# Router experts: the gate's product with its sigmoid is made by ScalarE straight from PSUM, and limited afterwards on VectorE

## The chip, the cores and the metric

The kernel runs on one core of one Trainium2 chip. The metric is the device time of one execution in microseconds (us), taken as the median over several executions. A profile of one execution lies beside it.

## The reference

Six blocks, each followed by a layer norm, act on an array of 4 x 256 tokens by 256 features: attention with a triangular solve, token-routed experts, router experts, retention, a recurrence, and a small mixture at the end. The change lies in the third block, the router experts, which computes

```python
gate_up = einsum('th,ehd->etd', x, gate_up_proj) + gate_up_proj_bias[:, None, :]   # 16 experts, 1024 tokens
gate, up = gate_up[..., ::2], gate_up[..., 1::2]
gate = minimum(gate, 7.0)
up = clip(up, -7.0, 7.0)
glu = gate * sigmoid(gate * 1.702)
out = einsum('etd,edh->eth', (up + 1.0) * glu, down_proj) + down_proj_bias[:, None, :]
out = (out * router_scores.T[:, :, None]).sum(axis=0)
```

Every expert is computed for every token; the score is zero where the router did not choose it.

## The kernel before

All of it is written by hand: each engine has its own instruction stream, and the streams meet at semaphores only. The function `layer0_experts_by_router_in` walks over 16 experts. The float32 products are made of float32r pieces: each operand is split into a `high` part (a rounding cast on ScalarE) and a `rest` part (the difference), and three matmuls (high x high, high x rest, rest x high) take the place of one.

One expert has four **units** n = 0..3: half of the tokens (n // 2, 512 of them) by half of the hidden features (n % 2, 128 of them). Below, a name with a number in brackets is that of the unit.

- TensorE: `project(n)` (L1377) makes 12 matmuls of 512 columns into two PSUM banks, first six for the gate (`gate_psum`), then six for `up` (`up_psum`). It waits until VectorE has read `up` of the unit two before, which used the same banks. `down(x, e, k)` (L1390), for four pairs of token tiles k, makes 12 matmuls of 256 columns each from `hid_high` and `hid_rest`. Its order is project(0) of expert x, the four downs of expert x-1, then project(1), (2), (3). A down with k < 2 waits for `rest(0)` and `rest(1)`, one with k >= 2 for `rest(2)` and `rest(3)`.
- VectorE: `take(n)` copies gate plus bias, limited, from PSUM (L1233), and `up` plus bias from PSUM (L1237). `combine(n)` (L1244) makes `hid` out of `up` and `gs`. `rest(n)` (L1251) makes `hid_rest` as `hid` less `hid_high`. `accumulate` (L1258) adds the down product times the score, eight instructions per expert. `stage` copies the next expert's bias and score. The order of one expert is combine(3) and rest(2) of the expert before, take(0), rest(3) and the accumulates of the expert before, take(1), combine(0), take(2), combine(1), rest(0), stage, take(3), combine(2), rest(1).
- ScalarE: the sigmoid of `gate` (L1160), the cast `hid_high` (L1154, called high(n) below), and the cast `w_high` of the next expert's weights in three parts (L1139). Its order is sigmoid(n), high(n-1), w_high part n; high(3) of the expert before stands in front of sigmoid(0).
- GpSimd: the product `gs` = gate times sigmoid (L1328), and `w_rest` in three parts (L1319), each after its `w_high`.
- The DMA queue of SyncE loads the weights two experts ahead; a load waits until `w_rest` has been made from the buffer's former content.

The buffers `gate`, `sig`, `gs`, `up` and `hid` have two halves each, for even and odd units.

Of the kernel before, what the change touches and what calls it, by code (L numbers as in the profile page):

```python
# [14 lines left out]
ACT = mybir.ActivationFunctionType  # L15
# [6 lines left out]
P = 128  # L22
# [1043 lines left out]
def layer0_experts_by_router_in(nc, io, consts, bank, g, sb, sem, dram):  # L1066


    E, F, K_TOP, ALPHA, LIMIT = 16, 256, 4, 1.702, 7.0
    NT = NB * TB  # L1070
    HT = NB * T // 2
    ident, xn, xt, neg_half, passed = (g[n] for n in ("ident", "xn", "xt", "neg_half", "passed"))
# [5 lines left out]
    top = sb("top", [P, NT, 8])  # L1078
    count = sb("count", [P, NT])
    score = sb("score", [P, E, NT])  # L1080
# [4 lines left out]
    w_high, w_rest = sb("w_high", [P, 2, 3, 2 * F], F32R), sb("w_rest", [P, 2, 3, 2 * F], F32R)  # L1085
    hid_high, hid_rest = sb("hid_high", [P, 2, NB * T], F32R), sb("hid_rest", [P, 2, NB * T], F32R)
    bias2, score2 = sb("bias2", [P, 2, 4]), sb("score2", [P, 2, NT])
    gate, sig, gs, up = (sb(n, [P, 2, HT]) for n in ("gate", "sig", "gs", "up"))
    hid = sb("hid", [P, 2, HT])
    norm = Norm(nc, g, sb, bank(6), 2)  # L1090
    stats, mv, rstd = sb("norm_stats", [P, NT, 6]), sb("norm_mv", [P, NT, 2]), sb("norm_rstd", [P, NT])
    rt_psum, rt_s, lg_psum, score_s, st_psum, st_s, bd_psum = (
        sem(n) for n in ("rt_psum", "rt_s", "lg_psum", "score_s", "st_psum", "st_s", "bd_psum"))
    gate_psum, up_psum, gate_s, sig_s, gs_s, up_s, hid_s, down_psum, acc_s = (
        sem(n) for n in ("gate_psum", "up_psum", "gate_s", "sig_s", "gs_s", "up_s", "hid_s", "down_psum", "acc_s"))
    route_s, stage_s, link_s = sem("route_s"), sem("stage_s"), sem("link_s")
    x_high_s, x_rest_s, w_high_s, w_rest_s, hid_high_s, hid_rest_s = (
        sem(n) for n in ("x_high_s", "x_rest_s", "w_high_s", "w_rest_s", "hid_high_s", "hid_rest_s"))
    UNITS = 4
# [20 lines left out]
    with nc.Block() as block:  # L1120
# [7 lines left out]

        @block.scalar
        def _(act):  # L1130
            nc.scalar.copy(x_high[:], xt[:]).then_inc(x_high_s, 1)

            def high_weights(x, e, part):
                if part == 0:
                    act.wait_ge(w_in[e], (x - e) * 16 + 32)
                    if type(x) is not int or x > 1:
                        act.wait_ge(down_psum, x * 4 + 4)
                    apart(act, passed)
                nc.scalar.copy(split(w_high, e, part), raw(e, part)).then_inc(w_high_s, 1)  # L1139

            for part in range(3):
                high_weights(0, 0, part)
            act.wait_ge(rt_psum, 1)
            nc.scalar.copy(rwt[:].rearrange("p k e -> p (k e)"), bank(0)[:, 0:CC * E]).then_inc(rt_s, 1)
            nc.scalar.copy(gubt[:].rearrange("p e n -> p n e"), bank(0)[:, CC * E:(CC + 4) * E].rearrange("p (n e) -> p n e", e=E)).then_inc(rt_s, 1)
            act.wait_ge(route_s, 9)
            nc.scalar.activation(eq[:], cum[:], ACT.Exp).then_inc(score_s, 1)

            def expert(x, e, first, last):
                def high(x, n):  # L1150
                    half, w = n // 2, n % 2
                    act.wait_ge(hid_s, x * UNITS + n + 3)
                    apart(act, passed)
                    nc.scalar.copy(hid_high[:, w, half * HT:half * HT + HT], hid[:, n % 2]).then_inc(hid_high_s, 1)  # L1154

                for n in range(UNITS):
                    if not n and not first:
                        high(x - 1, UNITS - 1)
                    act.wait_ge(gate_s, x * UNITS + n + 1)
                    nc.scalar.activation(sig[:, n % 2], gate[:, n % 2], ACT.Sigmoid, scale=ALPHA).then_inc(sig_s, 1)  # L1160
                    if n:
                        high(x, n - 1)
                    if n < 3 and not last:
                        high_weights(x + 1, 1 - e, n)
                    if first and n == 1:
                        act.wait_ge(st_psum, 1)
                        nc.scalar.copy(score_t[:], bank(4, 2)[0:E, :]).then_inc(st_s, 1)
                if last:
                    high(x, UNITS - 1)

            each_expert(act, expert)
            for b in range(NB):
                act.wait_ge(norm.turn_s, norm.before + b + 2)
                nc.scalar.copy(xt[:, :, b * T:b * T + T], bank(4 + b).rearrange("p (c t) -> p c t", c=CC)).then_inc(norm.xt_s, 1)

        @block.vector
        def _(dve):
            n = [0]
# [4 lines left out]
                dve.wait_ge(route_s, n[0])  # L1183

            dve.sem_inc(up_s, 2)
            dve.sem_inc(hid_s, 2)
            dve.sem_inc(hid_rest_s, 2)
            dve.wait_ge(x_high_s, 1)
# [40 lines left out]
            def expert(x, e, first, last):  # L1229
                def take(n):  # L1230
                    w = n % 2
                    dve.wait_ge(gate_psum, x * UNITS + n + 1)
                    nc.vector.tensor_scalar(gate[:, n % 2], bank(2 * (n % 2)), bias2[:, e, w:w + 1], LIMIT, ALU.add, ALU.min).then_inc(gate_s, 1)  # L1233
                    dve.wait_ge(hid_s, x * UNITS + n + 1)
                    dve.wait_ge(up_psum, x * UNITS + n + 1)

                    nc.vector.tensor_scalar(up[:, n % 2], bank(2 * (n % 2) + 1), bias2[:, e, 2 + w:3 + w], 1.0 - LIMIT, ALU.add,  # L1237
                                            ALU.max).then_inc(up_s, 1)

                def combine(x, n):  # L1240
                    dve.wait_ge(up_s, x * UNITS + n + 3)
                    dve.wait_ge(hid_rest_s, x * UNITS + n + 1)
                    dve.wait_ge(gs_s, x * UNITS + n + 1)
                    nc.vector.scalar_tensor_tensor(out=hid[:, n % 2], in0=up[:, n % 2], scalar=1.0 + LIMIT,  # L1244
                                                   in1=gs[:, n % 2], op0=ALU.min, op1=ALU.mult).then_inc(hid_s, 1)

                def rest(x, n):
                    half, w = n // 2, n % 2
                    part = slice(half * HT, half * HT + HT)
                    dve.wait_ge(hid_high_s, x * UNITS + n + 1)  # L1250
                    nc.vector.tensor_tensor(hid_rest[:, w, part], hid[:, n % 2], hid_high[:, w, part].bitcast(F32),  # L1251
                                            ALU.subtract).then_inc(hid_rest_s, 1)

                def accumulate(x, e, k):
                    dve.wait_ge(down_psum, x * 4 + k + 9)
                    dve.wait_ge(acc_s, x * 4 + k + 1)
                    for t in range(TB):
                        add = nc.vector.scalar_tensor_tensor(out=acc[:, k, t, :], in0=bank(4 + k)[:, t * C:t * C + C],  # L1258
                                                             scalar=score2[:, e, 2 * k + t:2 * k + t + 1], in1=acc[:, k, t, :],
                                                             op0=ALU.mult, op1=ALU.add)  # L1260
                    add.then_inc(acc_s, 1)

                def finish(x, e):

                    rest(x, 3)
                    for k in range(4):
                        accumulate(x, e, k)

                dve.wait_ge(stage_s, x * 2 + 2)
                if not first:  # L1270
                    combine(x - 1, 3)
                    rest(x - 1, 2)
                take(0)
                if not first:
                    finish(x - 1, 1 - e)
                take(1)
                combine(x, 0)
                if first:

                    dve.wait_ge(bd_psum, 1)  # L1280
                    nc.vector.tensor_tensor(acc[:].rearrange("p b t c -> p (b t c)"), bank(4, 4),
                                            xn[:].rearrange("p b t c -> p (b t c)"), ALU.add).then_inc(acc_s, 4)
                take(2)
                combine(x, 1)
                rest(x, 0)
                if not last:
                    stage(x + 1, 1 - e)
                take(3)
                combine(x, 2)
                rest(x, 1)  # L1290
                if last:
                    combine(x, 3)
                    rest(x, 2)
                    finish(x, e)
# [14 lines left out]
            for b in range(NB):  # L1309
                for t in range(TB):  # L1310
                    n = TB * b + t
# [4 lines left out]
        def _(pool):  # L1316
# [6 lines left out]
                rest_weights(0, 0, part)  # L1323

            def expert(x, e, first, last):
                for n in range(UNITS):
                    pool.wait_ge(sig_s, x * UNITS + n + 1)
                    nc.gpsimd.tensor_tensor(gs[:, n % 2], gate[:, n % 2], sig[:, n % 2], ALU.mult).then_inc(gs_s, 1)  # L1328
                    if n != 2 and not last:
                        rest_weights(x + 1, 1 - e, min(n, 2))  # L1330

            each_expert(pool, expert)
            pool.wait_ge(norm.var_s, norm.before + NB)
# [3 lines left out]
        def _(pe):  # L1337
# [3 lines left out]
            for n in range(4):  # L1341
                w, kind = n % 2, n // 2
# [25 lines left out]
            def expert(x, e, first, last):  # L1368
                def project(n):
                    half, w = n // 2, n % 2  # L1370
                    part = slice(half * HT, half * HT + HT)
                    pe.wait_ge(up_s, x * UNITS + n + 1)
                    for kind, done in ((0, gate_psum), (1, up_psum)):
                        col = slice(kind * F + w * P, kind * F + w * P + P)
# [630 lines left out]
```

## Time and profile before

| | |
|---|---|
| median of 3 runs | 1190.35 us (1190.09 to 1195.19) |
| span of the profiled execution, first to last instruction | 1184.7 us |
| profiled execution's own time | not given beside its span; the median stands 5.65 us above the span |
| router experts' stage in the span | about 550 to 911 us |

An engine's busy time is the sum of its instructions' durations. A wait is the idle time before an instruction, put down to what released it. Small differences of times on one engine come from pipelining: an instruction can start a little before the former one has ended.

### The profile page before, as it was taken

Reading aid. Unit: us, or ns where it says so; the run is one execution under the profiler, and the core shown is the slowest. Engines: PE = TensorE matmul, PEld = TensorE weight load, DVE = VectorE, ACT = ScalarE, POOL = GpSimd, SP = SyncE. Lnnn points to the kernel's source line nnn. Section 1 sums busy time; section 2 is a strip of 40 time slices with the busy share of each in tenths; the row PEclk is TensorE's granted clock in tenths of the full one; section 3 lists DMA queues with packets and bytes.
Section 4 is the critical chain, followed back from the end, with each engine's and each line's share of the span. In section 5 each row is a group of like instructions: output and inputs, shape, how many; then the busy total and the mean of one; then the engine's idle time right before and its main releaser. Section 6 shows DMA issues by size and latency. Waiting matters only on the chain. (4 is left out here: it accounts for less than half of the span.)

```text
span 1184.7 us, 18052 instructions
## 1 busy us (share of the span) xinstructions
PE 858.0 (72%) x6353; PEld 708.6 (60%) x6353; DVE 829.6 (70%) x1876; ACT 351.7 (30%) x749; POOL 246.4 (21%) x186
## 2 busy tenths in 40 slices
PE   2657987897899894896897989989886766110176
PEld 1536765775677783785676778778775544100065
DVE  4698777569677512554589898898987588688623
ACT  2735614622660401223233332332321311000100
POOL 1120020002000000003355454544441000222200
PEclk9667567657955756997899998989988999555578
DMA  3000000000000003000001001010300400000001
GB/s 93 1 20 1 2 1 21 3 1 1 13 1 2 12 2 102 10 0 27 27 27 54 27 27 53 27 49 31 104 1 1 145 0 1 0 0 0 0 1 36
DMA packets 23622, 27.37 MB, mean 23 GB/s; under 512 B 3376, under 2 KB 18928, under 8 KB 23552
## 3 DMA queue, kind: packets, MB, share of 16 engines
q1 hardware_dynamic: 23552, 26.44, 7.1%
q8 instruction: 44, 0.72, 0.3%
q14 instruction: 26, 0.21, 0.1%
HBM read 25.19 MB, written 1.05 MB: 22 GB/s over the span
## 5 line engine op out<-in xcount | busy, mean ns | idle before, releaser
L1328 POOL TENSOR_TENSOR l0f_gs<-l0f_gate,l0f_sig 128x512 f32<-128x512 f32 x64 | 100.5, 1570 | 114.9 <-ACT l0f_sig L1160 114.9
L1390 PE MATMUL ps<-l0f_w_high,l0f_hid_high 128*128 128x256 f32 x256 | 85.5, 334 | 47.6 <-DVE l0f_hid_rest L1251 47.6
L1377 PE MATMUL ps<-l0f_x_high,l0f_w_high 128*128 128x512 f32 x256 | 101.6, 397 | 0.6 <-issue 0.6
L1377 PE MATMUL ps<-l0f_x_rest,l0f_w_high 128*128 128x512 f32 x256 | 101.1, 395 | 0.0
L1377 PE MATMUL ps<-l0f_x_high,l0f_w_rest 128*128 128x512 f32 x256 | 100.8, 394 | 0.0
L1390 PEld LDWEIGHTS ps<-l0f_w_high,l0f_hid_high 128*128 128x128 f32 x256 | 60.5, 237 | 54.7 <-issue 33.0
L1244 DVE SCALAR_TENSOR_TENSOR l0f_hid<-l0f_up,l0f_gs 128x512 f32<-128x512 f32 x64 | 82.6, 1290 | 1.6 <-DVE l0f_hid_rest L1251 0.6
L1390 PE MATMUL ps<-l0f_w_rest,l0f_hid_high 128*128 128x256 f32 x256 | 82.9, 324 | 0.0
L1390 PE MATMUL ps<-l0f_w_high,l0f_hid_rest 128*128 128x256 f32 x256 | 82.8, 323 | 0.0
L1251 DVE TENSOR_TENSOR l0f_hid_rest<-l0f_hid,l0f_hid_high 128x512 fp32r<-128x512 f32 x64 | 76.1, 1189 | 0.2 <-ACT l0f_hid_high L1154 0.2
L1154 ACT CAST l0f_hid_high<-l0f_hid 128x512 fp32r<-128x512 f32 x64 | 39.7, 620 | 112.5 <-DVE l0f_hid L1244 112.5
L642 POOL COPY l0a_right<-l0a_left 128x512 bf16<-128x512 bf16 x24 | 24.1, 1049 | 232.9 <-DVE l0a_left L491 232.9
L777 PE MATMUL ps<-l0a_u,l0a_e_t 32*32 32x16 f32 (+2 forms) x768 | 69.7, 209 | 2.7 <-issue 1.6
L1258 DVE SCALAR_TENSOR_TENSOR l0f_acc<-ps,l0f_score,l0f_acc 128x256 f32<-128x256 f32 x128 | 54.8, 477 | 20.6 <-PE ps L1390 20.6
L584 DVE TENSOR_TENSOR l0a_invt<-l0a_inv,l0a_low 128x110 f32<-128x110 f32 (+35 forms) x244 | 67.4, 319 | 2.1
L773 PE MATMUL ps<-l0a_u,l0a_e_t 128*32 128x16 f32 x512 | 57.1, 216 | 6.9 <-ACT l0a_u L428 6.2
L514 DVE TENSOR_REDUCE l0a_rowmax<-ps 128x2 f32<-128x512 f32 x64 | 44.2, 690 | 24.8 <-PE ps L720 24.1
L777 PEld LDWEIGHTS ps<-l0a_u,l0a_e_t 32*32 32x32 f32 (+2 forms) x768 | 54.5, 141 | 10.6 <-issue 6.1
L1160 ACT ACTIVATE l0f_sig<-l0f_gate 128x512 f32<-128x512 f32 x64 | 40.4, 631 | 68.2 <-DVE l0f_gate L1233 68.1
L1390 PEld LDWEIGHTS ps<-l0f_w_rest,l0f_hid_high 128*128 128x128 f32 x256 | 60.4, 236 | 0.0
L1390 PEld LDWEIGHTS ps<-l0f_w_high,l0f_hid_rest 128*128 128x128 f32 x256 | 59.9, 234 | 0.0
L1319 POOL TENSOR_TENSOR l0f_w_rest<-l0f_wgu,l0f_w_high 128x512 fp32r<-128x512 f32 x32 | 43.4, 1356 | 78.5 <-ACT l0f_w_high L1139 78.5
(337 smaller groups left out, 2142.8 us busy)
## 6 DMA issues: line engine op xcount, KB each, us to landing
l0f_wgu<-in_L_ffn_gate_up_proj SPq DMA_DIRECT2D x16, 512.0 KB, 3.7
l0f_wd<-in_L_ffn_down_proj SPq DMA_DIRECT2D x16, 256.0 KB, 3.9
l1m_wv<-in_L_ffn_w_v SPq DMA_DIRECT2D x1, 2048.0 KB, 8.5
l1m_wo<-in_L_ffn_o_weights SPq DMA_DIRECT2D x1, 2048.0 KB, 14.0
l0a_x_in<-in_x SPq DMA_DIRECT2D x4, 256.0 KB, 2.7
l0a_x_res<-in_x SPq DMA_DIRECT2D x4, 256.0 KB, 2.7
l0x_ctx_n<-in_ctx SPq DMA_DIRECT2D x1, 1024.0 KB, 6.1
out<-l1m_fin SPq DMA_DIRECT2D x4, 256.0 KB, 2.1
```

The lines of the kernel that those rows point to most:

```text
L514: nc.vector.tensor_reduce(rowmax[:, 0, k, 2 * p:2 * p + 2], sc[:, :, 0:2 * P], AX, ALU.max)
L584: ins = nc.vector.tensor_tensor(tmp, inv[:, 0:k, j:j + 1].broadcast_to([P, k, hi - lo]), col, ALU.mult)
L773: mm = nc.tensor.matmul(dst, e_t[:, 0, h, P + Q * q:P + Q * q + Q], u1[:, 0, h, 0:D], start=True, stop=(q == 0), tile_position=(0, Q * q))
L777: mm = nc.tensor.matmul(dst, e_t[0:Q * q, 0, h, lo:lo + Q], u1[0:Q * q, t, h, 0:D], start=(t == 0), stop=True, tile_position=(0, Q * q))
L1160: nc.scalar.activation(sig[:, n % 2], gate[:, n % 2], ACT.Sigmoid, scale=ALPHA).then_inc(sig_s, 1)
L1244: nc.vector.scalar_tensor_tensor(out=hid[:, n % 2], in0=up[:, n % 2], scalar=1.0 + LIMIT, in1=gs[:, n % 2], op0=ALU.min, op1=ALU.mult).the ...
L1251: nc.vector.tensor_tensor(hid_rest[:, w, part], hid[:, n % 2], hid_high[:, w, part].bitcast(F32), ALU.subtract).then_inc(hid_rest_s, 1)
L1258: add = nc.vector.scalar_tensor_tensor(out=acc[:, k, t, :], in0=bank(4 + k)[:, t * C:t * C + C], scalar=score2[:, e, 2 * k + t:2 * k + t + ...
L1319: nc.gpsimd.tensor_tensor(split(w_rest, e, part), raw(e, part), split(w_high, e, part).bitcast(F32), ALU.subtract).then_inc(w_rest_s, 1)
L1328: nc.gpsimd.tensor_tensor(gs[:, n % 2], gate[:, n % 2], sig[:, n % 2], ALU.mult).then_inc(gs_s, 1)
L1377: mm = nc.tensor.matmul(bank(2 * (n % 2) + kind), a[:, e, k, col], b[:, k, part], start=(k == 0 and b is x_high and a is w_high), stop=(k ...
L1390: mm = nc.tensor.matmul(bank(4 + k)[:, t % 2 * C:t % 2 * C + C], a[:, w, t * P:t * P + P], b[:, e, 2, w * C:w * C + C], start=(w == 0 and ...
```

## The change

ScalarE no longer makes the sigmoid of a limited copy. It reads the gate product from PSUM, adds the bias and applies `Gelu_apprx_sigmoid`, that is z * sigmoid(1.702 z), in one activation; the result is `gs`. The limit is put on the result: VectorE takes the minimum of `gs` and the function's value at 7, into a new buffer `gm`, and `combine` reads `gm`. VectorE's copy of the gate out of PSUM and GpSimd's product are gone. GpSimd keeps only the three parts of `w_rest`, with no wait for a sigmoid between them. In `take(n)`, `up` comes first and the minimum second, after a wait for ScalarE. TensorE's `project` now waits for ScalarE's read of the gate bank (`gs_s`) as well as for VectorE's read of the `up` bank.

```diff
+    GLU_LIMIT = float(LIMIT / (1.0 + np.exp(-ALPHA * LIMIT)))
...
-    gate, sig, gs, up = (sb(n, [P, 2, HT]) for n in ("gate", "sig", "gs", "up"))
+    gs, gm, up = (sb(n, [P, 2, HT]) for n in ("gs", "gm", "up"))
...
                 for n in range(UNITS):
                     if not n and not first:
                         high(x - 1, UNITS - 1)
-                    act.wait_ge(gate_s, x * UNITS + n + 1)
-                    nc.scalar.activation(sig[:, n % 2], gate[:, n % 2], ACT.Sigmoid, scale=ALPHA).then_inc(sig_s, 1)
+                    w = n % 2
+                    act.wait_ge(gate_psum, x * UNITS + n + 1)
+                    act.wait_ge(stage_s, x * 2 + 1)
+                    act.wait_ge(gm_s, x * UNITS + n + 1)
+                    nc.scalar.activation(gs[:, n % 2], bank(2 * (n % 2)), ACT.Gelu_apprx_sigmoid,
+                                         bias=bias2[:, e, w:w + 1]).then_inc(gs_s, 1)
...
                 def take(n):
                     w = n % 2
-                    dve.wait_ge(gate_psum, x * UNITS + n + 1)
-                    nc.vector.tensor_scalar(gate[:, n % 2], bank(2 * (n % 2)), bias2[:, e, w:w + 1], LIMIT, ALU.add, ALU.min).then_inc(gate_s, 1)
                     dve.wait_ge(hid_s, x * UNITS + n + 1)
                     dve.wait_ge(up_psum, x * UNITS + n + 1)
-
                     nc.vector.tensor_scalar(up[:, n % 2], bank(2 * (n % 2) + 1), bias2[:, e, 2 + w:3 + w], 1.0 - LIMIT, ALU.add,
                                             ALU.max).then_inc(up_s, 1)
+                    dve.wait_ge(gs_s, x * UNITS + n + 3)
+                    nc.vector.tensor_scalar(gm[:, n % 2], gs[:, n % 2], GLU_LIMIT, None, ALU.min).then_inc(gm_s, 1)
 
                 def combine(x, n):
                     dve.wait_ge(up_s, x * UNITS + n + 3)
+                    dve.wait_ge(gm_s, x * UNITS + n + 3)
                     dve.wait_ge(hid_rest_s, x * UNITS + n + 1)
-                    dve.wait_ge(gs_s, x * UNITS + n + 1)
...
-                for n in range(UNITS):
-                    pool.wait_ge(sig_s, x * UNITS + n + 1)
-                    nc.gpsimd.tensor_tensor(gs[:, n % 2], gate[:, n % 2], sig[:, n % 2], ALU.mult).then_inc(gs_s, 1)
-                    if n != 2 and not last:
-                        rest_weights(x + 1, 1 - e, min(n, 2))
+                for part in range(3):
+                    if not last:
+                        rest_weights(x + 1, 1 - e, part)
...
                 def project(n):
                     half, w = n // 2, n % 2
                     part = slice(half * HT, half * HT + HT)
+                    pe.wait_ge(gs_s, x * UNITS + n + 1)
                     pe.wait_ge(up_s, x * UNITS + n + 1)
```

## Rows read from the trace of the kernel before

**Rows 1.** The page's first part: busy us (share of the span) xinstructions.

```profile
PE 858.0 (72%) x6353; PEld 708.6 (60%) x6353; DVE 829.6 (70%) x1876; ACT 351.7 (30%) x749; POOL 246.4 (21%) x186
```

**Rows 2.** Waits from 551 to 905: us in total, times, longest.

```profile
PE ps L1390 <- DVE l0f_hid_rest L1251: 47.6, 19, 4.2
...
DVE l0f_acc L1258 <- PE ps L1390: 17.2, 33, 0.9
DVE l0f_up L1237 <- PE ps L1377: 14.1, 31, 1.5
```

**Rows 3.** Stretches: length, then busy us (instructions) by engine; TensorE's granted clock follows POOL.

```profile
632.01:653.03 21.02, 17.16 (x98) 14.72 (x97) 18.83 (x27) 6.64 (x11) 10.61 (x7) 1.00 0.12 37
589.96:889.92 299.96, 258.32 (x1346) 226.81 (x1345) 263.12 (x378) 92.87 (x154) 148.41 (x98) 0.91 0.12 39
...
667.00:670.50 3.50, 3.50 (x21) 3.50 (x22) 3.50 (x5) 1.25 (x2) 0.96 (x1) 0.68 0.35 93
```

**Rows 4.** Timeline of one expert's cycle: start, duration, engine, instruction [idle before, releaser].

```profile
632.01 0.40 PE L1377 MATMUL ps<-l0f_x_high,l0f_w_high 128*128 128x512 f32 x1
...
633.60 0.75 DVE L1233 TENSOR_SCALAR l0f_gate<-ps,l0f_bias 128x512 f32<-128x512 f32 x1 [0.51 <-PE ps L1377]
635.03 0.75 DVE L1237 TENSOR_SCALAR l0f_up<-ps,l0f_bias 128x512 f32<-128x512 f32 x1 [0.68 <-PE ps L1377]
...
637.75 0.75 DVE L1237 TENSOR_SCALAR l0f_up<-ps,l0f_bias 128x512 f32<-128x512 f32 x1 [0.15 <-PE ps L1377]
638.41 1.74 DVE L1244 SCALAR_TENSOR_TENSOR l0f_hid<-l0f_up,l0f_gs 128x512 f32<-128x512 f32 x1
640.08 1.78 DVE L1251 TENSOR_TENSOR l0f_hid_rest<-l0f_hid,l0f_hid_high 128x512 fp32r<-128x512 f32 x1
...
644.04 1.75 DVE L1251 TENSOR_TENSOR l0f_hid_rest<-l0f_hid,l0f_hid_high 128x512 fp32r<-128x512 f32 x1
...
649.33 0.68 DVE L1251 TENSOR_TENSOR l0f_hid_rest<-l0f_hid,l0f_hid_high 128x512 fp32r<-128x512 f32 x1
```

**Rows 5.** The same cycle on TensorE and GpSimd.

```profile
638.30 1.31 POOL L1319 TENSOR_TENSOR l0f_w_rest<-l0f_wgu,l0f_w_high 128x512 fp32r<-128x512 f32 x1 [1.92 <-ACT l0f_w_high L1139]
...
645.85 0.38 PE L1390 MATMUL ps<-l0f_w_high,l0f_hid_high 128*128 128x256 f32 x1 [2.77 <-DVE l0f_hid_rest L1251]
...
650.06 0.38 PE L1390 MATMUL ps<-l0f_w_high,l0f_hid_high 128*128 128x256 f32 x1 [1.09 <-DVE l0f_hid_rest L1251]
...
653.03 0.40 PE L1377 MATMUL ps<-l0f_x_high,l0f_w_high 128*128 128x512 f32 x1
```

**Rows 6.** The page's costliest groups: xcount | busy us, mean ns of one | idle before.

```profile
L1328 POOL TENSOR_TENSOR l0f_gs<-l0f_gate,l0f_sig 128x512 f32<-128x512 f32 x64 | 100.5, 1570 | 114.9 <-ACT l0f_sig L1160 114.9
...
L1244 DVE SCALAR_TENSOR_TENSOR l0f_hid<-l0f_up,l0f_gs 128x512 f32<-128x512 f32 x64 | 82.6, 1290 | 1.6 <-DVE l0f_hid_rest L1251 0.6
...
L1251 DVE TENSOR_TENSOR l0f_hid_rest<-l0f_hid,l0f_hid_high 128x512 fp32r<-128x512 f32 x64 | 76.1, 1189 | 0.2 <-ACT l0f_hid_high L1154 0.2
L1154 ACT CAST l0f_hid_high<-l0f_hid 128x512 fp32r<-128x512 f32 x64 | 39.7, 620 | 112.5 <-DVE l0f_hid L1244 112.5
```

**Rows 7.** Groups of the whole span by line and shape, for prices.

```profile
L1233 DVE TENSOR_SCALAR l0f_gate<-ps,l0f_bias 128x512 f32<-128x512 f32 x64 | 47.6, 743 | 8.2 <-PE ps L1377 8.1
L440 ACT ACTIVATE l0a_e_t<-ps 128x768 f32<-128x768 f32 x64 | 47.4, 832 | 21.6 <-PE ps L752 21.6
L1160 ACT ACTIVATE l0f_sig<-l0f_gate 128x512 f32<-128x512 f32 x64 | 40.4, 631 | 68.2 <-DVE l0f_gate L1233 68.1
L420 ACT ACTIVATE l0a_e_nat<-ps,l0a_negmax 128x256 f32<-128x256 f32 x64 | 32.0, 501 | 10.9 <-DVE l0a_negmax L520 10.9
...
L1556 DVE TENSOR_SCALAR l1r_gd<-l1r_gn 128x512 f32<-128x512 f32 x4 | 1.7, 427 | 0.1
```

**Rows 8.** Groups from 480 to 900: ScalarE's table load at the sigmoid's line.

```profile
L1160 ACT ACT_TABLE_LOAD x1 | 1.3, 1283 | 0.0
```

More of the change, by code:

```diff
@@ L1093, in layer0_experts_by_router_in @@
         sem(n) for n in ("rt_psum", "rt_s", "lg_psum", "score_s", "st_psum", "st_s", "bd_psum"))
-    gate_psum, up_psum, gate_s, sig_s, gs_s, up_s, hid_s, down_psum, acc_s = (
-        sem(n) for n in ("gate_psum", "up_psum", "gate_s", "sig_s", "gs_s", "up_s", "hid_s", "down_psum", "acc_s"))
+    gate_psum, up_psum, gs_s, gm_s, up_s, hid_s, down_psum, acc_s = (
+        sem(n) for n in ("gate_psum", "up_psum", "gs_s", "gm_s", "up_s", "hid_s", "down_psum", "acc_s"))
     route_s, stage_s, link_s = sem("route_s"), sem("stage_s"), sem("link_s")
@@ L1130, in _ @@
         def _(act):
+            act.sem_inc(gs_s, 2)
             nc.scalar.copy(x_high[:], xt[:]).then_inc(x_high_s, 1)
@@ L1185, in _ @@
             dve.sem_inc(up_s, 2)
+            dve.sem_inc(gm_s, 2)
             dve.sem_inc(hid_s, 2)
@@ L1238, in take @@
                                             ALU.max).then_inc(up_s, 1)
+                    dve.wait_ge(gs_s, x * UNITS + n + 3)
+                    nc.vector.tensor_scalar(gm[:, n % 2], gs[:, n % 2], GLU_LIMIT, None, ALU.min).then_inc(gm_s, 1)
                 def combine(x, n):
                     dve.wait_ge(up_s, x * UNITS + n + 3)
+                    dve.wait_ge(gm_s, x * UNITS + n + 3)
                     dve.wait_ge(hid_rest_s, x * UNITS + n + 1)
-                    dve.wait_ge(gs_s, x * UNITS + n + 1)
                     nc.vector.scalar_tensor_tensor(out=hid[:, n % 2], in0=up[:, n % 2], scalar=1.0 + LIMIT,
-                                                   in1=gs[:, n % 2], op0=ALU.min, op1=ALU.mult).then_inc(hid_s, 1)
+                                                   in1=gm[:, n % 2], op0=ALU.min, op1=ALU.mult).then_inc(hid_s, 1)
                 def rest(x, n):
```

## The prediction, made before the changed kernel was run

> **What bounds the kernel now.** The page's first part shows TensorE and VectorE both busy for about 70% of the span, which does not say who waits for whom [rows 1]. The waits of the router experts' stage do: TensorE's one large wait is that of `down` for VectorE's `hid_rest`, 47.6 us, while VectorE waits for TensorE in many small pieces, 17.2 and 14.1 us in all [rows 2]. So the two hand work to each other in a ring. Next the stretches: fourteen experts' cycles, from one project(1) to that of fourteen experts later, take 299.96 us, 21.43 us each; VectorE is busy 263 of them, 88%, TensorE at a granted clock of 0.91. One cycle that held the full clock took 21.02 us [rows 3].
>
> The timeline of that cycle shows the ring; t is the time after the first matmul of project(1), at 632.01 [rows 4, 5]. TensorE runs project(1), (2), (3) and the next expert's project(0) without a stop, to t = 10.9 (four times twelve matmuls, 2.72 us for a project), then stands still until rest(1) has ended on VectorE (t = 13.78) and starts down at 13.84. Its second half (k = 2, 3) waits again, for rest(3) (ends 18.00), and starts at 18.05; 2.97 us later, at 21.02, the next project(1) starts. So the cycle is: the time until rest(1), then the time from rest(1) to rest(3), 4.2 us, then 3.0 us. VectorE is the longer arm. Why it is long is seen in durations: rest(3) takes 0.68 us with GpSimd idle, but rest(1) 1.75, rest(0) 1.78 and combine(1) 1.74 while GpSimd works [rows 4]. combine(1) starts at 6.40, GpSimd's `w_rest` at 6.29 for 1.31 us, to 7.60, and combine(1) ends at 8.14, 0.54 later, as if it had begun its work only when GpSimd had ended [rows 4, 5]. The means of 1290 and 1189 ns against 680 say the same for all 128 instructions [rows 6].
>
> **The change, part by part.** *GpSimd's product goes*: 64 instructions of 1570 ns [rows 6], four a cycle. What remains there is three `w_rest` a cycle. Of VectorE's eight combines and rests a cycle, at 1290 and 1189 ns, the excess over 680 is 4 x 0.61 + 4 x 0.51 = 4.5 us; most of it goes.
>
> *VectorE's gate copy goes, a minimum comes*: 743 ns from PSUM against a one-input operation of the same size in SBUF at 427 [rows 7]. That is 0.3 us saved, four times a cycle.
>
> *ScalarE's activation* changes from SBUF without a bias (631 ns) to PSUM with a bias. The nearest rows are 501 ns for 256 columns from PSUM with a per-partition operand, and 832 ns for 768 columns from PSUM without one [rows 7]; the 512 columns lie between these ends, and I take 0.70. ScalarE is busy 6.6 of 21 us [rows 3], so the 0.07 more is only paid where VectorE waits for it.
>
> *The new wait*: the minimum waits for ScalarE, which has the cast high(n-1) and a part of `w_high` ahead of its activation; behind the minimum are queued the combine and the rests, and behind them TensorE. So I walk the cycle again, with these steps: following operations on VectorE start 0.08 us before the former's end (638.41 against 638.50 [rows 4]), so up costs 0.66, combine and rest 0.60, the minimum 0.35; a cast on ScalarE is 0.62 [rows 6]; a hop between engines 0.1 (rest(1) to matmul: 0.06). TensorE hands over `up` at 3.02, 5.74 and then 2.72 later each, as before.
>
> - up(1) 3.02, min(1) 3.68, combine(0) 4.03 to 4.71. In the old kernel it ran to 4.9.
> - ScalarE: high(0) 4.81, `w_high` part 1 5.35 to 5.97, activation(2) 5.89 to 6.59. GpSimd: `w_rest` part 1 from 6.07 to 7.38.
> - up(2) 5.74, min(2) ready to start at 6.69. Here a choice: no row shows whether a one-input operation is held up by GpSimd as the two-input ones are. If it is, it ends 0.3 after 7.38, at 7.7; if not, combine(1) behind it is held until 7.38 and ends 0.54 later, at 7.9 against 8.3. I take held, the dearer end.
> - combine(1) 7.62 to 8.30, high(1) to 9.02, `w_high` part 2 to 9.56, `w_rest` part 2 9.66 to 10.97, activation(3) 9.48 to 10.18. VectorE: rest(0) to 8.9, the stage copies about 0.3 (what rows 4 leave between rest(0) and rest(1) after three steps), up(3) 9.2 to 9.95, min(3) held to 11.3, combine(2) to 11.9, rest(1) to 12.5. Down starts at 12.6 instead of 13.84.
> - combine(3) to 13.1, high(3) 13.2 to 13.8, activation(0) of the next expert to 14.4; VectorE rest(2), up(0) to 14.35, min(0) 14.5 to 14.9, rest(3) to 15.55. That is 3.05 after rest(1) instead of 4.2. Down's second half starts at 15.6, the next project(1) 2.97 later, at 18.6.
>
> With the minimum not held, both holds fall away in part and the same walk gives 17.9.
>
> The Trainium skill's page "SBUF — State Buffer", section "Who interferes with whom", says that GpSimd and a VectorE instruction with two SBUF inputs, or one in a two-port mode (it names float32 scalar operations from SBUF), exclude each other for the whole instruction; by it the minimum is held and the cycle 18.6, without it 17.9. No row here shows that for the minimum.
>
> *TensorE's added wait* for the gate's read costs nothing: project(3) at 5.46 needs activation(1), possible from 1.59, when the old gate copy was released, to about 2.3; project(0) at 8.2 needs activation(2), ended at 6.6. If an activation came later than up, TensorE would pay the difference. *The weights*: `w_rest` part 2 ends at 11.0, as early as before or earlier, so the loads are no later.
>
> **The clock.** In the old kernel 0.91 over 14 cycles means that 18% of the time, 3.9 us a cycle, was at half (1.2 GHz) instead of 2.4 GHz; one such stretch is the start of a down after its pause, at 0.68 [rows 3]. It costs 1.9 us of TensorE work a cycle, but only 0.41 was seen (21.43 less 21.02), as down's second half waits for rest(3) anyway. In the new kernel this cover is 0.1 us, so each fall would count in full. But the pause shrinks from 2.9 to 1.7 us, and the cycle of rows 4 kept 1.00 with pauses of 2.77 and 1.09. I take the full clock.
>
> **The sum.** 14 x (21.43 - 18.6) = 39.6 us. The first and the last expert lie outside the 14; their rest(1) and rest(3) lose the same holds, and I take 2 us each as an estimate, of 2.8. Together 43.6. The trace's span is 1184.7 us and the median lies 5.65 above it, which the change does not touch: 1190.35 - 43.6 = 1147 (0.963). The likeliest case's own range is 1134 (minimum not held: 14 x 3.5 + 4 = 53, and 3 for the walk) to 1156.
>
> **Rivals.**
>
> *The clock goes on falling* as often: 14 x 1.9 = 27 us come back, 1174. For it: 1.7 us of pause remain in each cycle. Against it: the cycle that kept 1.00.
>
> *The ring pays its hops.* VectorE and ScalarE now alternate inside a unit: combine(0) to high(0), combine(1) to high(1), combine(3) to high(3), activation(0) to min(0), and the two between TensorE and VectorE. At 0.3 us instead of 0.1, six hops cost 1.2 us a cycle, 17 in all: 1164. For it: VectorE has almost no waits for ScalarE today [rows 6], so it is untried. Against it: the hop seen is 0.06.
>
> *Slower: the table is loaded again and again.* One load takes 1283 ns [rows 8]. If the new function shared no table with the casts between the activations, there would be up to six loads on the ring's path in each cycle (before and after activations 2, 3 and 0). From three a cycle on (3.8 us against 2.8) the change loses; six would make 14 x (7.7 - 2.8) = 68 us more, 1258. For it: a different function. Against it: 64 sigmoids stood between the same casts with a single load at their line [rows 8]. The Trainium skill's page "ScalarE: Activation LUTs", section "Table sets: the hidden batching unit", says that plain copies are in every set and prices a switch of sets at about 2.66 us; by its first half this case does not occur.
>
> *Nothing moves*: it would take VectorE's work to be off the ring, against which stand the 47.6 us of TensorE's wait [rows 2].
>
> **Chances.** Forecast as walked, with either form of the minimum, 0.70; falling clock 0.13; dear hops 0.09; tables 0.03; nothing, or another new wait that eats all, 0.05. A measurement of this kernel can tell about 0.5%, 6 us, from no change. All but the last two cases are faster by over 0.5%: 0.92; within 0.5%: 0.04; slower by over 0.5%: 0.04. The range reaches from the unheld minimum to the falling clock: 1134 to 1174.
>
> **What the new profile would show.** combine(0), rest(2), rest(3) and combine(3) at 0.68 us and only operations beside `w_rest` longer; the minimum near 0.43, and near 1.0 for units 2 and 3 if held; the activation near 0.70; one table load at its line; a cycle of 18.6 us; down's wait near 1.7 us and its second wait near nothing; a granted clock near 1.00 in the stage. The prediction is wrong if the clock stays near 0.9, if min(n) waits long for the activation, or if TensorE waits for `gs_s` at project.

## The result, and the profile after

The changed kernel takes 1146.5 us in the median of four runs (1142.94 to 1152.62) against 1191.03 for the kernel before. The ratio is 0.9622, with a 95% interval from 0.9589 to 0.9654: 45 us less, where 44 were forecast. Its profiled execution has a span of 1142.2 us, 42.5 less than before. That execution took 1143.98 us, 1.8 more than its span, and all later ones lie 1.7 to 2.0 above theirs; so the 5.65 us that the prediction laid on the old span were hardly a fixed distance, but they cancel in the forecast of a difference.

The page's first part of the changed kernel answers to [rows 1]:

```profile
PE 839.5 (73%) x6353; PEld 687.3 (60%) x6353; DVE 758.8 (66%) x1876; ACT 352.0 (31%) x749; POOL 140.8 (12%) x122
```

VectorE has as many instructions as before and 71 us less busy time; GpSimd has 64 instructions fewer; ScalarE's busy time is the same. Where the cycles stand is seen in the stretches of the changed kernel: the fourteen cycles from project(1) to project(1), and one of them. The columns are those of [rows 3].

```profile
590.24:850.82 260.58, 240.06 (x1346) 206.31 (x1345) 199.12 (x378) 93.31 (x154) 54.88 (x42) 1.00 0.14 45
645.93:664.56 18.63, 17.15 (x98) 14.74 (x97) 14.23 (x27) 6.67 (x11) 3.92 (x3) 1.00 0.13 42
```

A cycle takes 260.58 / 14 = 18.61 us instead of 21.43, at a granted clock of 1.00 (2.4 GHz) throughout, instead of 0.91. So the fourteen give 39.4 of the span's 42.5 us. VectorE is busy 14.2 us of a cycle instead of 18.8.

Where VectorE's time went is in the groups of the changed kernel from 540 to 870 (the minimum, the activation, combine, rest); they answer to [rows 6] and [rows 7]:

```profile
L1244 DVE TENSOR_SCALAR l0f_gm<-l0f_gs 128x512 f32<-128x512 f32 x64 | 45.6, 713 | 8.0 <-ACT l0f_gs L1165 4.8
L1165 ACT ACTIVATE l0f_gs<-ps,l0f_bias 128x512 f32<-128x512 f32 x64 | 43.9, 685 | 25.0 <-PE ps L1382 25.0
L1250 DVE SCALAR_TENSOR_TENSOR l0f_hid<-l0f_up,l0f_gm 128x512 f32<-128x512 f32 x64 | 43.8, 684 | 1.5
L1257 DVE TENSOR_TENSOR l0f_hid_rest<-l0f_hid,l0f_hid_high 128x512 fp32r<-128x512 f32 x64 | 43.6, 682 | 0.2 <-ACT l0f_hid_high L1156 0.2
```

The mean of combine has fallen from 1290 to 684 ns and that of rest from 1189 to 682, while what they do is unchanged. The minimum's mean of 713 hides two kinds. The timeline of one cycle of the changed kernel parts them (t = 0 is 645.93):

```profile
649.62 0.42 DVE L1244 TENSOR_SCALAR l0f_gm<-l0f_gs 128x512 f32<-128x512 f32 x1
...
652.54 1.06 DVE L1244 TENSOR_SCALAR l0f_gm<-l0f_gs 128x512 f32<-128x512 f32 x1
...
656.08 1.03 DVE L1244 TENSOR_SCALAR l0f_gm<-l0f_gs 128x512 f32<-128x512 f32 x1 [0.26 <-ACT l0f_gs L1165]
657.03 0.68 DVE L1250 SCALAR_TENSOR_TENSOR l0f_hid<-l0f_up,l0f_gm 128x512 f32<-128x512 f32 x1
657.64 0.68 DVE L1257 TENSOR_TENSOR l0f_hid_rest<-l0f_hid,l0f_hid_high 128x512 fp32r<-128x512 f32 x1
...
660.84 0.69 DVE L1257 TENSOR_TENSOR l0f_hid_rest<-l0f_hid,l0f_hid_high 128x512 fp32r<-128x512 f32 x1
```

and GpSimd and TensorE in the same cycle:

```profile
652.00 1.32 POOL L1325 TENSOR_TENSOR l0f_w_rest<-l0f_wgu,l0f_w_high 128x512 fp32r<-128x512 f32 x1 [3.75 <-ACT l0f_w_high L1141]
655.53 1.30 POOL L1325 TENSOR_TENSOR l0f_w_rest<-l0f_wd,l0f_w_high 128x512 fp32r<-128x512 f32 x1 [2.22 <-ACT l0f_w_high L1141]
...
658.46 0.36 PE L1395 MATMUL ps<-l0f_w_high,l0f_hid_high 128*128 128x256 f32 x1 [1.46 <-DVE l0f_hid_rest L1257]
```

min(1) takes 0.42 us with GpSimd idle. min(2) starts at 652.54, GpSimd's instruction ends at 653.32, and min(2) ends at 653.60. min(3) ends at 657.11, GpSimd's at 656.83. Both end 0.28 us after GpSimd, so the one-input minimum is held as well; the two-input combine(1) of [rows 4] ended 0.54 after. rest(1) ends at t = 12.39 (12.5 in the prediction's walk), down starts at 12.53 (12.6), rest(3) ends at 15.60 (15.55), the next project(1) starts at 18.63 (18.6).

### The profile page after: what moved, and what is told of

Same layout as the page of the kernel before. It is cut to its first block and busy times, and to the rows that moved or that the text cites. A ratio compares the mean times of both kernels' runs of the same rounds, so it can differ in the third digit from the quotient of the medians.

```text
span 1142.2 us, 18090 instructions
## 1 busy us (share of the span) xinstructions
PE 839.5 (73%) x6353; PEld 687.3 (60%) x6353; DVE 758.8 (66%) x1876; ACT 352.0 (31%) x749; POOL 140.8 (12%) x122
## 5 line engine op out<-in xcount | busy, mean ns | idle before, releaser
L1395 PE MATMUL ps<-l0f_w_high,l0f_hid_high 128*128 128x256 f32 x256 | 75.2, 294 | 23.8 <-DVE l0f_hid_rest L1257 23.3
L1241 DVE TENSOR_SCALAR l0f_up<-ps,l0f_bias 128x512 f32<-128x512 f32 x64 | 48.0, 749 | 48.3 <-PE ps L1382 48.1
L1395 PE MATMUL ps<-l0f_w_rest,l0f_hid_high 128*128 128x256 f32 x256 | 72.3, 283 | 0.0
L1395 PE MATMUL ps<-l0f_w_high,l0f_hid_rest 128*128 128x256 f32 x256 | 72.3, 282 | 0.0
L1395 PEld LDWEIGHTS ps<-l0f_w_high,l0f_hid_high 128*128 128x128 f32 x256 | 48.8, 191 | 33.1 <-issue 19.9
L1382 PEld LDWEIGHTS ps<-l0f_x_high,l0f_w_high 128*128 128x128 f32 x256 | 49.3, 193 | 11.4 <-issue 1.4
L1382 PEld LDWEIGHTS ps<-l0f_x_high,l0f_w_rest 128*128 128x128 f32 x256 | 49.1, 192 | 10.5
L420 ACT ACTIVATE l0a_e_nat<-ps,l0a_negmax 128x256 f32<-128x256 f32 (+1 forms) x128 | 51.8, 452 | 10.9 <-DVE l0a_negmax L520 10.8
L1382 PEld LDWEIGHTS ps<-l0f_x_rest,l0f_w_high 128*128 128x128 f32 x256 | 49.1, 192 | 9.7
L717 PE MATMUL ps<-l0a_masks,l0a_identb 128*128 128x256 bf16 x128 | 48.1, 376 | 9.2 <-ACT l0a_e_nat L420 7.7
L791 PE MATMUL ps<-l0a_rhs,l0a_inv_t 32*32 32x16 f32 x896 | 51.5, 207 | 4.4 <-DVE l0a_rhs L537 4.4
```

The source lines that it names most:

```text
L420: ex = nc.scalar.activation(e_nat[:, h, lo:hi], sc[:, lo:hi], ACT.Exp, scale=0.25, bias=negmax[:, s, h:h + 1], accum_out=den[:, s, h:h + 1])
L717: nc.tensor.matmul(dst[:, P:3 * P], identb[:], masks[:, k, :], start=True, stop=False, skip_group_check=True)
L791: mm = nc.tensor.matmul(bank(SOLVE_BANK[gr])[rows, i * D:i * D + D], inv_t[rows, 1 - t, h, :], src, start=True, stop=True, tile_position=( ...
L1382: mm = nc.tensor.matmul(bank(2 * (n % 2) + kind), a[:, e, k, col], b[:, k, part], start=(k == 0 and b is x_high and a is w_high), stop=(k ...
L1395: mm = nc.tensor.matmul(bank(4 + k)[:, t % 2 * C:t % 2 * C + C], a[:, w, t * P:t * P + P], b[:, e, 2, w * C:w * C + C], start=(w == 0 and ...
```

## The experiments

Each series ran beside the kernel before (1190.85 us in that of e1 to e4, 1191.44 in that of e5 to e8); the cycle is the mean of the fourteen from project(1) to project(1). Ratios are to the kernel before.

| kernel | median us | ratio (95% interval) | cycle us | clock in the cycles |
|---|---|---|---|---|
| before | 1191.03 | 1 | 21.43 | 0.91 |
| changed | 1146.5 | 0.962 (0.959 to 0.965) | 18.61 | 1.00 |
| e1_pool_mult | 1213.92 | 1.020 (1.014 to 1.026) | 22.72 | 0.90 |
| e2_no_product | 1135.36 | 0.951 (0.947 to 0.956) | 17.70 | 1.00 |
| e3_weights_moved | 1123.48 | 0.941 (0.935 to 0.947) | 16.95 | 1.00 |
| e4_order_only | 1149.56 | 0.963 (0.958 to 0.968) | 18.45 | 1.00 |
| e5_before_moved | 1174.66 | 0.986 (0.979 to 0.993) | 20.23 | 0.93 |
| e6_product_vector | 1161.98 | 0.977 (0.969 to 0.984) | 19.63 | 1.00 |
| e7_changed_again | 1147.09 | 0.962 (0.956 to 0.969) | 18.62 | 1.00 |
| e8_weights_moved_again | 1124.67 | 0.944 (0.938 to 0.950) | 16.96 | 1.00 |

### A GpSimd product that nobody needs, put back

```diff
-                for part in range(3):
-                    if not last:
-                        rest_weights(x + 1, 1 - e, part)
+                for n in range(UNITS):
+                    pool.wait_ge(gs_s, x * UNITS + n + 3)
+                    pool.wait_ge(idle_s, x * UNITS + n + 1)
+                    nc.gpsimd.tensor_tensor(idle[:, n % 2], xt[:, 0, 0:HT], xt[:, 1, 0:HT], ALU.mult).then_inc(idle_s, 1)
+                    if n != 2 and not last:
+                        rest_weights(x + 1, 1 - e, min(n, 2))
```

> The changed kernel, with one GpSimd product of 128x512 float32 per unit put back (of two tiles that nothing writes in the stage, into a buffer that nothing reads); it starts when ScalarE's activation of the unit is done, and nobody waits for it. Theory (the hold of GpSimd on VectorE made the old cycle long): each unit's product holds the minimum or the operation behind it, two or three more holds of about 1.3 us on the chain of a cycle, so 14 x (2.6 to 3.9) = 36 to 55 us more than the changed kernel: 1183 to 1202 us, about the kernel before; the granted clock in the stage falls below 1.00 again. Rival (the gain came from the shorter hand-over and the gate copy that is gone): nobody waits for this product, so 1147 us.

It took 1213.92 us, 67 more than the changed kernel and 23 more than the kernel before; no engine waits for the product, so the hand-over theory has no place for it. Its cycles on VectorE and GpSimd show what it does:

```profile
692.88 1.06 DVE L1245 TENSOR_SCALAR l0f_gm<-l0f_gs 128x512 f32<-128x512 f32 x1
693.86 1.77 DVE L1251 SCALAR_TENSOR_TENSOR l0f_hid<-l0f_up,l0f_gm 128x512 f32<-128x512 f32 x1
...
692.33 1.32 POOL L1326 TENSOR_TENSOR l0f_w_rest<-l0f_wgu,l0f_w_high 128x512 fp32r<-128x512 f32 x1 [2.35 <-ACT l0f_w_high L1142]
693.61 1.47 POOL L1337 TENSOR_TENSOR l0f_idle<-xt 128x512 f32<-128x512 f32 x1
```

The minimum waits out the weights' piece, and combine behind it waits out the product (its end, 695.63, is 0.55 after 695.08). In a cycle combine(1), combine(2), rest(1) and rest(3) are at 1.75 to 1.77 again. With min(2) that is an excess of 0.64 + 4 x 1.08 = 5.0 us a cycle, against 0.64 + 0.61 = 1.25 in the changed kernel: 3.7 more, inside the 2.6 to 3.9 that were expected. The time is 12 us above the expected range all the same. The cycle grew by 4.1 us and not 3.7, with the clock back at 0.90 (some cycles take 22.4, some 23.5); and 9 us more lie outside the fourteen, 5.5 before the first and 3.5 after the last (595.72 against 590.24; 1208.8 - 913.87 against 1142.2 - 850.82). Of the 5.5, 2.8 are there before the stage's first project matmul (556.06 against 553.31), where the edit changes nothing. The cause is shown; the size was set too small, by the clock and the ends.

### The kernel before, without the product

```diff
-                    dve.wait_ge(gs_s, x * UNITS + n + 1)
+                    dve.wait_ge(sig_s, x * UNITS + n + 1)
...
-                                                   in1=gs[:, n % 2], op0=ALU.min, op1=ALU.mult).then_inc(hid_s, 1)
+                                                   in1=sig[:, n % 2], op0=ALU.min, op1=ALU.mult).then_inc(hid_s, 1)
```

GpSimd's loop is that of the changed kernel. One line more is not shown: the sigmoid waits until combine has read `sig` of two units before. The result lacks the factor `gate`, so this kernel asks for a time and does not do the same work.

> The kernel before with GpSimd's product left out: combine multiplies up by the sigmoid alone, so a part of the computation is missing. VectorE's gate copy from PSUM and its place in the chain stay. Theory (the hold): the walk with the old steps gives rest(1) at 11.35, down at 11.45, rest(3) 3.1 us later and a cycle of about 17.6 us: 1190 - 14 x 3.8 - 4 = 1133 us, even below the changed kernel, since the gate copy reads PSUM and cannot be held while the minimum is. Rival (the gate copy's 743 ns against the minimum's 427 mattered): 14 x 1.2 = 17 us of the 44 would be missing beside the changed kernel, 1164 us.

1135.36 us with a cycle of 17.70 (17.6 expected). VectorE still makes the slow copy from PSUM, four a cycle, and the kernel is 11 us below the changed one. The product that is left out was GpSimd's, so VectorE has the same number of operations in both, with the copy in the place of the minimum. Its busy time does not tell why: a cycle has 14.93 us of it here and 14.23 in the changed kernel. The place does. Three of VectorE's operations of one cycle, gate(2), up(2) and combine(1), with project(1) at 645.52:

```profile
649.83 0.75 DVE L1234 TENSOR_SCALAR l0f_gate<-ps,l0f_bias 128x512 f32<-128x512 f32 x1
651.26 0.75 DVE L1238 TENSOR_SCALAR l0f_up<-ps,l0f_bias 128x512 f32<-128x512 f32 x1 [0.68 <-PE ps L1376]
651.93 1.18 DVE L1245 SCALAR_TENSOR_TENSOR l0f_hid<-l0f_up,l0f_sig 128x512 f32<-128x512 f32 x1
```

The copy of unit 2 is made while VectorE would wait for `up` anyway; the minimum stands behind `up`, on the way to combine. GpSimd's piece then falls on combine(1) itself, which ends at t = 7.59, against 8.27 in the changed kernel, where the held minimum has the combine behind it. The next cast and GpSimd's next piece are as much later there (9.60 against 8.93); behind that piece come min(3) and combine(2) instead of combine(2) alone, another 0.34. Together they are the 1.0 us by which rest(1) ends earlier without the product (11.38 against 12.39).

### The weights' split moved

```diff
                     if not n and not first:
                         high(x - 1, UNITS - 1)
+                    if n == 1 and not last:
+                        high_weights(x + 1, 1 - e, 1)
...
-                    if n < 3 and not last:
-                        high_weights(x + 1, 1 - e, n)
+                    if n == 0:
+                        if not first:
+                            high_weights(x, e, 2)
+                        if not last:
+                            high_weights(x + 1, 1 - e, 0)
...
-                for part in range(3):
+                if not first:
+                    pool.wait_ge(hid_rest_s, x * UNITS + 2)
+                    rest_weights(x, e, 2)
+                for part in range(2):
                     if not last:
                         rest_weights(x + 1, 1 - e, part)
```

> The changed kernel, the same work, with the split of the next weights moved to where VectorE does nothing that GpSimd can hold: part 1 directly behind part 0 on ScalarE, and the down weights' part one cycle later, GpSimd's piece of it after rest(3), beside the accumulates. Theory (what is left of VectorE's arm is the two held minima): min(2) and min(3) take 0.43, ScalarE's activations no longer stand behind the weights' casts, rest(1) ends at about t = 10.8, with project(0)'s end at 10.9; TensorE then never waits and a cycle is its own work, 10.9 + 5.9 = 16.8 us: 1147 - 14 x 1.8 - 2 = 1120 us. Rival (hops between ScalarE and VectorE set the rest): the minima are shorter but wait for ScalarE instead, and the time stays above 1140.

1123.48 us, and 1124.67 in the second series, where the changed kernel took 1147.09: 22 us less for the same work. Two of a cycle's three pieces have moved; part 0 stays where it was. The fourteen cycles of the first one:

```profile
587.63:824.93 237.30, 236.95 (x1346) 206.24 (x1345) 180.44 (x378) 93.31 (x154) 54.37 (x42) 1.00 0.16 53
```

TensorE is busy 236.95 of 237.30 us. VectorE is busy 180 us, 19 less than in the changed kernel, with the same 378 instructions. GpSimd in one of its cycles:

```profile
703.26 1.29 POOL L1330 TENSOR_TENSOR l0f_w_rest<-l0f_wd,l0f_w_high 128x512 fp32r<-128x512 f32 x1 [10.42 <-DVE l0f_hid_rest L1262]
707.13 2.59 POOL L1330 TENSOR_TENSOR l0f_w_rest<-l0f_wgu,l0f_w_high 128x512 fp32r<-128x512 f32 x2 [2.58 <-ACT l0f_w_high L1141]
```

All three pieces lie beside the accumulates (703.01 to 704.66 for the first four of them) or in VectorE's wait for project(1) and beside its copy of `up` from PSUM, which keeps its 0.75 us; the accumulates keep their time. All minima are at 0.42 or 0.43. The cycle is 16.95 where 16.8 was expected: TensorE's own work. It is 1.66 us shorter than the changed kernel's. The two holds that are gone were 1.25 of that; the minima's waits for ScalarE, 0.12 and 0.26 us, went with the casts that stood in front of the activations.

### ScalarE's order alone

```diff
+                activate(0)
+                if not first:
+                    high(x - 1, UNITS - 1)
+                if not last:
+                    high_weights(x + 1, 1 - e, 0)
+                activate(1)
+                for n in range(1, UNITS):
+                    if n < 3 and not first:
+                        activate(n + 1)
+                    high(x, n - 1)
+                    if n < 3 and not last:
+                        high_weights(x + 1, 1 - e, n)
```

`activate(n)` is the changed kernel's activation with its three waits.

> The changed kernel with another order on ScalarE only: the activation of unit n+1 is put ahead of high(n-1) and the weights' cast, and that of the next expert's unit 0 ahead of high(3). Theory (held minima): the activations are ready sooner but min(2) and min(3) still end with GpSimd's piece, so 1147 us within 4. Rival (VectorE waits for ScalarE's queue): the 0.26 us wait of min(3) and the delay of activation(2) go, 0.5 to 0.8 us a cycle, 1136 to 1140 us.

1149.56 us, no difference that can be told from the changed kernel. Its minima show why:

```profile
692.19 1.31 DVE L1256 TENSOR_SCALAR l0f_gm<-l0f_gs 128x512 f32<-128x512 f32 x1
...
695.64 1.36 DVE L1256 TENSOR_SCALAR l0f_gm<-l0f_gs 128x512 f32<-128x512 f32 x1
```

They start earlier and take 1.31 and 1.36 us instead of 1.06 and 1.03: what was a wait for ScalarE is now a longer hold. The cycle is shorter by 0.17 us, 2 us in fourteen, below what the runs resolve.

### The kernel before with the weights moved

The edit is that of e3_weights_moved on the kernel before; GpSimd's product stays, with the weights' pieces behind the product of unit 0.

> The kernel before, the same work, with only the weights' split moved as in e3_weights_moved: the sigmoid, VectorE's gate copy and GpSimd's product stay. It asks how much of the time the place of GpSimd's work gives by itself. Theory (each GpSimd instruction costs what VectorE operation it lies beside): rest(0) and combine(3) are no longer held, while combine(1) and rest(1) still are, by the products; the walk gives a cycle of 18.6 to 19.6 us: 1190 - 14 x 2.3 = 1158 us (1151 to 1165). Rival (only the number of GpSimd instructions counts, seven a cycle as before): 1185 to 1190.

1174.66 us: 17 less than before, not 33. Its two kinds of cycle stand side by side in the stretches (one with a fallen clock, one without):

```profile
650.23:670.65 20.42, 18.36 (x98) 16.16 (x97) 17.31 (x27) 6.71 (x11) 10.04 (x7) 0.92 0.12 40
670.65:689.89 19.24, 17.17 (x99) 14.73 (x98) 17.20 (x27) 6.72 (x11) 10.04 (x7) 1.00 0.10 36
```

At the full clock a cycle takes 19.24 us, inside the 18.6 to 19.6 of the walk; but 12 of the 14 were near 20.4. The VectorE side is nearly equal in both (17.31 and 17.20 us busy), TensorE's is 1.2 us longer. So the length of the walk held and the assumed clock did not. The holds are not all where the expectation put them: in the cycle from 670.65 combine(0) takes 1.72 us, rest(0) 1.78 and rest(1) 1.76, while combine(1) and combine(3) are at 0.68 and 0.69. The right length is in part luck. This is the falling-clock rival of the prediction, seen in another kernel. The remaining difference to the expected 1158 is the cycle: 14 x (20.23 - 19.1) = 16 us.

### The product on VectorE

```diff
+                def product(x, n):
+                    dve.wait_ge(hid_s, x * UNITS + n + 1)
+                    dve.wait_ge(sig_s, x * UNITS + n + 1)
+                    nc.vector.tensor_tensor(gs[:, n % 2], gate[:, n % 2], sig[:, n % 2], ALU.mult).then_inc(gs_s, 1)
...
+                    if n:
+                        product(x, n - 1)
```

It stands between the gate copy and `up` in `take(n)`, and that of unit 3 ahead of combine(3); GpSimd keeps the weights only. The waits that keep `sig` and `gate` from being overwritten too early, now on VectorE's product, are not shown.

> The kernel before with the product of gate and sigmoid moved from GpSimd to VectorE, between the next unit's gate copy and its up; sigmoid and gate copy stay, the weights' split is where it was. It asks what the one-pass activation brings beyond taking the product off GpSimd. Theory: VectorE gets 64 more operations of 0.68 us, and the product of unit 2 is held by GpSimd's piece; rest(1) ends at 12.7, rest(3) at 16.6, a cycle is 19.7 us: 1190 - 14 x 1.75 - 2 = 1163 us. Rival (only the hold counts, VectorE has room): as the changed kernel or below, 1147 or less.

1161.98 us, a cycle of 19.63 (19.7 expected). The two-input product of unit 2 is held (1.65 us, from 699.67, beside GpSimd from 699.46). So taking the product off GpSimd gives 29 us even when VectorE has to make it in 64 more operations, and the activation that makes it on the way, with the minimum in the place of copy and product, gives the other 15.

### The two repeats

> The changed kernel again, beside the others on this chip: 1147 us within 4 by either theory, and a cycle of 18.6 us.

> e3_weights_moved again, on the same chip as the changed kernel: 14 x (18.61 - 16.95) = 23 us below it, 1123 us within 4, if the cycle sets the time; the first series gave 1123.48 with a wide spread.

Both landed where expected, 1147.09 and 1124.67 us, on one chip with e5_before_moved and e6_product_vector.

## Why the prediction was right

**What bounds.** The ring between VectorE and TensorE was the right place. The waits of the changed kernel from 540 to 870 answer to [rows 2]:

```profile
DVE l0f_up L1241 <- PE ps L1382: 48.1, 32, 3.0
...
PE ps L1395 <- DVE l0f_hid_rest L1257: 23.3, 16, 2.5
```

TensorE waits half as long for `hid_rest`, 23.3 us instead of 47.6, and VectorE now waits 48.1 us for `up`, instead of 14.1. VectorE's arm is still the longer one, by the 1.4 us before down in each cycle; e3_weights_moved takes that away, and TensorE's own work is what is left.

**The hold of GpSimd on VectorE** was the main cause. Put back where nobody waits for it, a GpSimd product costs 67 us (e1); taken out of the kernel before, it gives 56 (e2, which does not do the same work). By the Trainium skill's page "SBUF — State Buffer", section "Who interferes with whom", a float32 scalar operation from SBUF is held as well: the trace agrees, 1.06 and 1.03 us against 0.42. The choice of the held end was right, 18.6 us a cycle and not 17.9.

**The gate copy against the minimum.** The prediction counted 0.3 us saved four times a cycle. That is so for the two minima that are free (0.42 to 0.43 against 0.74), but the two held ones are longer than the copy, 1.06 and 1.03; the four minima of a cycle take 2.94 us, four copies 2.98. e2 keeps the copy and has the shorter cycle, as the copy can be made ahead of `up` and the minimum stands behind it. In the walk this was contained; as a separate gain it did not exist.

**The activation** was taken at 0.70 and measured 0.685.

**The new waits.** VectorE waited for ScalarE 4.8 us in the stage (the minimum's group above), 0.26 of it before min(3) in the cycle shown, and e4 shows that this was inside the hold. TensorE has no wait of its own for `gs_s` in the profile. The dear hops did not come: min(0) starts at 660.50, 0.03 after the activation ended.

**The clock** stayed at 1.00 in the fourteen cycles. TensorE's idle time before down, by its rows, was 1.37 to 1.47 us there and once 1.75; in e6_product_vector it was 1.63 to 1.73, with a second one of 0.76 to 0.85 in the same cycle, and the clock stayed too; in e5_before_moved it was about 2.0 (2.06 in the stretch with the fallen clock, 1.95 in the other), and the clock fell in 12 of 14. So the full clock was right with little room, and a chance of 0.13 for its fall was not too much. The kernel before lost 0.41 us a cycle to it, so some 14 x 0.41 = 6 of the 39 us are the clock's, an estimate. A fall in every cycle was priced too dear in the prediction: 1.9 us of TensorE's work, from the mean clock of the whole cycle, idle time included. By [rows 3] TensorE's work is 258.32 / 14 = 18.45 us a cycle against 17.16 at the full clock, 1.3 more, and e5's pair of cycles prices a fall at 1.2 us where little covers it. That rival would have given about 1147 + 14 x 1.2 = 1164 us, not 1174.

**The ends.** 4 us were taken for the first and the last expert. The last one gave 3.7: from project(1) to the last down matmul 16.59 us (850.82 to 867.41) against 20.3. The first gave 0.9 (572.64 to 590.24 against 571.47 to 589.96, from the first matmul of its project(2)), but begins 1.2 later. 0.45 us of it are there ahead of the first changed instruction (the activation of L1149 starts at 556.34, that of before at 555.89). The other 0.73 lie in the sixteen matmuls that stand before project(2) on TensorE and that the change does not touch (L1364): 7.19 us from 565.52, at a granted clock of 0.50, against 6.46 from 565.08 at 0.56; They took 6.95 in e7_changed_again, the same kernel as the changed one, 6.45 in e5_before_moved and 6.79 to 7.19 in the others. So this part is the clock's; whether the change has a hand in it stays open. ScalarE's timeline of the changed kernel shows what became of the table load:

```profile
558.50 1.28 ACT L1165 ACT_TABLE_LOAD   x1 [1.85 <-DVE l0f_bias L1230]
559.79 0.69 ACT L1165 ACTIVATE l0f_gs<-ps,l0f_bias 128x512 f32<-128x512 f32 x1
```

There is one table load at the line, as forecast, with 64 activations and the casts between them. By the Trainium skill's page "ScalarE: Activation LUTs", section "Table sets: the hidden batching unit", copies are in every set: the trace agrees. It does not show the price of a switch that the prediction gave from that page, 2.66 us: the load takes 1.28 us and the activation starts 0.01 us after its end. But this load now begins only when the bias copy is done. In the kernel before it ran at 556.22, in ScalarE's idle time, and the first sigmoid started at 559.06. The activation starts 0.7 us later than the sigmoid did. The prediction had no term for that, and none was needed: high(0) starts at 563.40 against 562.96, later only by the 0.45 that were there before.

## What to carry to other kernels

If VectorE instructions of one shape have two durations in the timeline, look at what GpSimd does in that moment: here the number of GpSimd's instructions mattered less than the place of each. When work is taken off GpSimd, walk one cycle with what is left on it; the same pieces beside an accumulate or in a wait cost nothing, and moving two of a cycle's three gave half as much again as the whole change. An operation that can be made while its engine waits for something else may be longer and still be the cheaper one (e2). A pause on TensorE costs a second time where the clock falls after it, so the walk of a cycle should be checked for the pause that it leaves.

## What the runs showed of the hardware that was not expected

GpSimd's own instruction is not slowed by the minimum, once it has started first (1.30 to 1.32 us, as with VectorE idle); VectorE takes all of the loss. The other way round GpSimd pays: in the cycle of [rows 4] its product takes 1.29 us at 635.09, where it starts first, and 1.74 and 1.64 at 639.56 and 643.60, where it starts while a combine is running. The accumulates, with one input in PSUM and one in SBUF, are not held: four of them take 1.65 us beside GpSimd's 1.29 us piece in e3_weights_moved (from 703.01) and also in the changed kernel with GpSimd idle (from 661.44).

In e4_order_only a minimum that started 0.28 us after GpSimd took 1.31 us, in the changed kernel one that started 0.54 after took 1.06: start plus duration is the same point after GpSimd's end (0.28). The hold is for the whole of GpSimd's instruction and not a slowing in proportion.

A pause of about 2.0 us before down was followed by a fallen clock in 12 cycles of e5_before_moved and not in 2 (20.4 and 19.24 us); the two that were spared had pauses of 1.95 and 2.04 us, no shorter than the others'. In the kernel before, with pauses of 2.77 to 2.87 us, it fell in 12 of the 14 as well, and the cycle of [rows 4] is one of the two that kept it. In e1_pool_mult, with 4.0 to 4.4 us, it fell in all 14. So the length of that one pause does not decide it alone; what does is not shown.
